# Flamingo block on one core: the experts' first tiles inside the last attention step, two routing groups, two banks for y, and 14 products that nothing reads

### Which function is being tuned?

```python
# x, ctx: (16, 128, 128); 16 heads of 8; 8 experts of 176 hidden units, the best 2 of each token, and a shared one
x = x + tanh(g_xattn[0]) * attention(layernorm(x), ctx, ctx, mask)     # softmax, w_q, w_k, w_v, w_out with biases
xf = layernorm(x).reshape(-1, 128)                                     # 2048 tokens
scores = softmax(xf @ gate_w.T)
_, idx = top_k(scores + gate_b, 2)
rw = zeros((T, 8)).at[arange(T)[:, None], idx].add(take_along_axis(scores, idx, -1))
h = silu((einsum('td,edh->teh', xf, w1) + b1) * (einsum('td,edh->teh', xf, w3) + b3))
y = einsum('te,ted->td', rw, einsum('teh,ehd->ted', h, w2) + b2)
z = silu((xf @ sw1 + sb1) * (xf @ sw3 + sb3)) @ sw2 + sb2
return x + tanh(g_ffn[0]) * (y + z).reshape(shape)
```

### What was edited?

- Routing groups: batches 0 to 7 and 8 to 15, in place of 0 to 3, 4 to 7 and 8 to 15. The first group is computed in the last step only; nothing of routing is left in steps 5 and 6.
- Layer 1 of tiles 0 and 1 stands inside the last attention step, as do their z3 copies; the gate of tile 0 stands in the middle of the first group's routing, that of tile 1 behind the division of batch 14. The banks of the ring are dealt in another order.
- y of the chunks alternates between two banks, and each is turned in place; the wait ahead of a chunk's first layer 2 product changes with it.
- The rest of the last pairs' work is spread over other tiles, `attn` has four slots, and the division of batch 15 stands ahead of the residual of pair 6 on VectorE.
- 11 products of 512 columns ahead of the first scores and 3 behind them, into banks that nothing reads before they are overwritten.

```diff
@@ -49,7 +49,7 @@
 MASKED = -(2.0 ** 60)
 QSCALE = float(DK) ** -0.5
 BF16_ONES = 1.0 + 0x3F80 / 2.0 ** 23
-ROUTED = slice(0, 4), slice(4, 8), slice(8, 16)
+ROUTED = slice(0, 8), slice(8, 16)
 ROUTE_STEPS = 23
 
 
@@ -73,9 +73,10 @@
         prob_banks = ctx.enter_context(nc.psum_tensor("prob_banks", [P, 2, 512], F32))
         qk_bank, in_bank, value_bank, out_bank = [
             ctx.enter_context(nc.psum_tensor(f"bank{k}", [P, 512], F32)) for k in range(4)]
-        z1_bank = [score_banks[:, 0, :], score_banks[:, 1, :], qk_bank[:, :]]
-        z3_bank = [in_bank[:, :], prob_banks[:, 0, :], prob_banks[:, 1, :]]
-        y_bank, yt_bank = value_bank, out_bank
+
+        z1_bank = [score_banks[:, 0, :], qk_bank[:, :], prob_banks[:, 0, :]]
+        z3_bank = [score_banks[:, 1, :], in_bank[:, :], prob_banks[:, 1, :]]
+        y_bank = [value_bank, out_bank]
 
         w_sb = sb("w_sb", [P, 4 * D])
         cols_sb = sb("cols_sb", [P, 5])
@@ -115,7 +116,7 @@
         probs = sb("probs", [P, PROB_RING, 2, G * P])
         values = sb("values", [P, 2 * P])
         recip = sb("recip", [P, H])
-        attn = sb("attn", [P, 2, D])
+        attn = sb("attn", [P, 4, D])
         attn_t = sb("attn_t", [P, 2 * P])
         x1 = sb("x1", [P, B, D])
         bn2 = sb("bn2", [P, 2, 6])
@@ -542,7 +543,9 @@
                 if pair_exists(j):
                     cut_weights(j)
 
-            cut_x(LAST_STEP - 3)
+            cut_x(4)
+            scale2(5)
+            normalise2(5)
 
             def cut_hidden(n):
                 pool.wait_ge(s_hid_hi, n + 1)
@@ -551,12 +554,13 @@
                                    ALU.subtract).then_inc(s_hid_lo, 1)
 
             def behind_attention(n):
-                for k, first in (5, 0), (6, 4), (7, 8):
+                for k, first in (6, 4), (7, 8):
                     if n == first:
                         scale2(k)
                     if n == first + 1:
                         normalise2(k)
-                    if n == first + 3:
+                for k, at in (5, 6), (6, 10), (7, 14):
+                    if n == at:
                         cut_x(k)
 
             for n in range(ALL_TILES - LATE_TILES):
@@ -649,6 +653,18 @@
                 act_e.dma_start(dst[:], src).then_inc(s_first, 16)
             act_e.wait_ge(s_first, N_FIRST)
             act_e.activation(tanh_g[:], cols_sb[:, 3:5], ACT.Tanh).then_inc(s_tanh, 1)
+
+            def copy_z3(n):
...
             for j in range(FIRST_STEP, LAST_STEP + 1):
                 if j == FIRST_STEP + 3:
@@ -670,18 +686,18 @@
                     copy_xn_t(j + 3)
                 if batch_exists(2 * j - 1):
                     copy_values(2 * j - 1)
-                if j == 5:
+                if j == LAST_STEP:
                     route_exp(0)
-                if j == 7:
-                    copy_weights(0, qk_bank)
                 if pair_exists(j):
                     weights_hi(j)
                 if batch_exists(2 * j):
                     exp(2 * j, 1)
-                if j == 7:
-                    route_exp(1)
+                if j == LAST_STEP:
+                    copy_z3(0)
                 if pair_exists(j - 3):
                     copy_xn2_t(j - 3)
+                if j == LAST_STEP:
+                    copy_z3(1)
                 if pair_exists(j + 3) and j + 3:
                     cut_qk0(j + 3)
                 if batch_exists(2 * j + 2):
@@ -697,21 +713,10 @@
                 if pair_exists(j - 3):
                     cut_x_hi(j - 3)
 
+            copy_weights(0, out_bank)
             act_e.activation(unused[:], half[:, 0:1], ACT.Silu)
             act_e.wait_ge(s_const, N_CONST)
             act_e.wait_ge(s_rest, 1)
...
@@ -727,39 +732,40 @@
             def copy_y(c):
                 act_e.wait_ge(s_layer2, TILES * (c + 1))
                 need(act_e, s_y_t, c)
-                act_e.activation(y_t[:], y_bank[:, :], ACT.Copy, scale=tanh_g[:, 1:2]).then_inc(s_y_sb, 1)
+                act_e.activation(y_t[:], y_bank[c % 2][:, :], ACT.Copy, scale=tanh_g[:, 1:2]).then_inc(s_y_sb, 1)
 
             def behind_attention(n):
                 if n == 0:
+                    copy_values(15)
+                if n == 1:
                     copy_attn_t(6)
-                    copy_values(15)
-                for k, first in (5, 0), (6, 4), (7, 8):
-                    if n == first + 2:
+                if n == 5:
+                    copy_attn_t(7)
+                if n == 7:
+                    copy_weights(1, out_bank)
+                for k, first in (5, 3), (6, 8), (7, 11):
+                    if n == first:
                         copy_xn2_t(k)
-                    if n == first + 3:
+                    if n == first + 1:
                         copy_logits(k)
                         cut_x_hi(k)
-                if n == 4:
-                    copy_attn_t(7)
-                if n == 8:
-                    copy_weights(1, out_bank)
-                if n == 12:
-                    route_exp(2)
-                if n == 21:
-                    copy_weights(2, out_bank)
+                if n == 14:
+                    route_exp(1)
                 if n == 23:
-                    copy_weights(3, out_bank)
+                    copy_weights(2, value_bank)
+                if n == 25:
+                    copy_weights(3, value_bank)
 
             for n in range(ALL_TILES + 2):
-                if n < ALL_TILES:
+                behind_attention(n)
+                if 2 <= n < ALL_TILES:
                     copy_z3(n)
-                behind_attention(n)
                 if 1 <= n <= ALL_TILES:
                     silu(n - 1)
                 if 2 <= n:
                     cut_hi(n - 2)
                 c, m = tile_of(n)
-                if c and m == LAG - 1 and c < CHUNKS:
+                if c and m == LAG and c < CHUNKS:
                     copy_y(c - 1)
             copy_y(CHUNKS - 1)
 
@@ -828,8 +834,8 @@
                 r = recip[:].rearrange("p (g h c) -> p g h c", g=2, c=1)
                 dve.reciprocal(r, t[:, :, :, DK:DK + 1]).then_inc(s_recip, 1)
                 dve.wait_ge(s_recip, b + 1)
-                need(dve, s_attn_t, b // 2)
-                dve.tensor_tensor(attn[:, b % 2].rearrange("p (g h d) -> p g h d", g=2, d=DK), t[:, :, :, 0:DK],
+                need(dve, s_attn_t, b // 2 - 1)
+                dve.tensor_tensor(attn[:, b % 4].rearrange("p (g h d) -> p g h d", g=2, d=DK), t[:, :, :, 0:DK],
                                   r.broadcast_to([P, 2, GROUP, DK]), ALU.mult).then_inc(s_attn, 1)
 
             def residual(k):
+            def gate(n):
...
             for j in range(FIRST_STEP, LAST_STEP + 1):
                 if batch_exists(2 * j - 2):
                     divide(2 * j - 2)
@@ -920,12 +936,8 @@
                     row_max(2 * j + 2, 0)
                 if j >= 0 and pair_exists(j + 3):
                     add_of_mask(j + 3)
-                if j == 5:
+                if j == LAST_STEP:
                     route(0, 0, 1)
-                if j == 6:
-                    route(0, 8, 14)
-                if j == 7:
-                    route(1, 0, 1)
                 if pair_exists(j - 2):
                     residual(j - 2)
                 if pair_exists(j + 4):
@@ -945,18 +957,14 @@
                     pad_k(2)
                     dve.memset(last_rows[:], 1.0).then_inc(s_ones, 1)
                     dve.memset(act_last[:], 0.0).then_inc(s_rest, 1)
-                if j == 6:
-                    route(0, 15, 22)
-                if j == 7:
-                    route(1, 2, 11)
+                if j == LAST_STEP:
+                    route(0, 2, 11)
+                    gate(0)
+                    route(0, 12, 22)
                 if batch_exists(2 * j + 3):
                     row_max(2 * j + 3, 0)
                 if j >= -1 and pair_exists(j + 3):
                     cut_qk1(j + 3)
-                if j == 5:
-                    route(0, 2, 7)
-                if j == 7:
-                    route(1, 12, 22)
                 if pair_exists(j - 2):
                     stats2(j - 2)
                 if batch_exists(2 * j + 3):
@@ -964,16 +972,7 @@
                     cut_max(2 * j + 3)
 
             divide(14)
...
+            gate(1)
             def weigh(n):
...
@@ -999,33 +998,32 @@
             def finish(c):
                 dve.wait_ge(s_y_t, c + 1)
                 x1_c = x1[:, 4 * c:4 * c + 4, :].rearrange("p n d -> p (n d)")
-                dve.tensor_tensor(x1_c, yt_bank[:, :], x1_c, ALU.add).then_inc(s_result, 1)
+                dve.tensor_tensor(x1_c, y_bank[c % 2][:, :], x1_c, ALU.add).then_inc(s_result, 1)
 
             def behind_attention(n):
-                if n == 1:
-                    residual(6)
                 if n == 2:
                     divide(15)
+                    residual(6)
                 if n == 3:
                     stats2(6)
-                if n == 5:
+                if n == 6:
```

(191 more changed lines are left out.)

21 lines of the change are left out of this document (1 added, 20 removed).

### What did one profiled run look like?

The page is one execution under the profiler, slowest core; times in us unless marked ns, Lnnn a source line. Parts: engine busy times, 40 slices in busy tenths (PEclk is TensorE's granted clock), DMA queues, the critical chain, the costliest instruction groups (busy, mean ns, idle before and its releaser), DMA issues.

```text
span 280.3 us, 5820 instructions
## 1 busy us (share of the span) xinstructions
PE 226.1 (81%) x2024; PEld 159.6 (57%) x2024; DVE 198.5 (71%) x388; ACT 167.5 (60%) x317; POOL 171.2 (61%) x193
## 2 busy tenths in 40 slices
PE   0638798877698987987676995987999999999963
PEld 0323455554475654655454774765778788878831
DVE  6465759887488879767547254489967899889970
ACT  2211264736276654566647264887679888888860
POOL 5884468766497663656429446464548776768640
PEclk9985569999799999899979699997999999999985
DMA  7187747373745635005213122203343234324301
GB/s 228 33 221 223 207 136 202 115 201 107 205 125 149 179 109 134 4 4 103 52 42 112 53 62 77 77 3 111 93 157 96 75 123 149 108 77 116 112 1 39
DMA packets 28662, 30.98 MB, mean 111 GB/s; under 512 B 4344, under 2 KB 20984, under 8 KB 28632
## 3 DMA queue, kind: packets, MB, share of 16 engines
q1 hardware_dynamic: 26848, 29.60, 36.3%
q10 hardware_dynamic: 760, 0.79, 1.1%
q0 software_dynamic: 1024, 0.21, 0.5%
HBM read 25.07 MB, written 4.26 MB: 105 GB/s over the span
## 4 chain that ended last, share of the span: by engine, by line
POOL 29%; PE 21%; issue 19%; DMA 9%; DVE 9%; SPq 9%; ACT 2%; POOLq 1%; DVEq 0%; ACTq 0%
POOL hid_lo L550 21%; DMA parts_scratch<-qk_parts 6%; SPq L359 4%; DVE neg_max L812 3%; POOL xn L483 2%; PE score_banks L1067 2%; PE score_banks L1091 2%; SPq L364 2%; DMA xin<-xc 1%; PE bank L1127 1%; DMA stack<-parts_scratch 1%; DVE stack L770 1%; PE bank L1266 1%; PE prob_banks L1067 1%; POOL stack L501 1%
## 5 line engine op out<-in xcount | busy, mean ns | idle before, releaser
L550 POOL TENSOR_TENSOR hid_lo<-xin,hid_hi 128x512 fp32r<-128x512 f32 x50 | 72.8, 1464 | 48.1 <-ACT hid_hi L725 46.7
L991 DVE SCALAR_TENSOR_TENSOR xin<-act,ecols_sb,weight_rows 128x512 f32<-128x512 f32 x44 | 47.9, 1088 | 9.8 <-POOL hid_lo L550 5.4
L812 DVE TENSOR_REDUCE neg_max<-score_banks 128x8 f32<-128x1024 f32 x32 | 39.0, 1218 | 16.7 <-PE score_banks L1091 16.6
L501 POOL DMA_DIRECT2D stack<-max_t x32 | 19.7, 616 | 31.8 <-ACT max_t L595 31.8
L602 ACT ACTIVATE probs<-prob_banks 128x1024 f32<-128x1024 f32 x32 | 32.4, 1013 | 10.4 <-PE prob_banks L1104 10.4
L725 ACT ACTIVATE hid_hi<-xin 128x512 fp32r<-128x512 f32 x52 | 32.5, 624 | 9.5 <-DVE xin L991 9.5
L975 DVE SCALAR_TENSOR_TENSOR stack<-score_banks,ecols_sb,stack 128x512 f32<-128x512 f32 (+1 forms) x35 | 26.1, 746 | 16.7 <-ACT stack L713 8.6
L713 ACT ACTIVATE stack<-prob_banks,ecols_sb 128x512 f32<-128x512 f32 x32 | 21.8, 682 | 16.6 <-PE prob_banks L1250 16.5
L720 ACT ACTIVATE act<-stack 128x512 f32<-128x512 f32 x48 | 30.0, 625 | 1.6 <-ACT weight_t L644 1.2
L1260 PE MATMUL bank<-hid_hi,we_hi 128*128 128x512 f32 x52 | 22.4, 431 | 4.0 <-ACT y_t L730 2.6
L1266 PE MATMUL bank<-hid_lo,we_hi 128*128 128x512 f32 x52 | 22.0, 423 | 2.0 <-POOL hid_lo L550 1.7
(11 more groups left out here) (142 smaller groups left out, 579.2 us busy)
## 6 DMA issues: line engine op xcount, KB each, us to landing
weight_rows<-routing_scratch SPq DMA_DIRECT2D x16, 256.0 KB, 3.3
parts_scratch<-qk_parts SPq DMA_DIRECT2D x7, 384.0 KB, 4.9
stack<-parts_scratch SPq DMA_DIRECT2D x14, 192.0 KB
we_in<-experts SPq DMA_DIRECT2D x7, 312.0 KB, 4.7
xin<-xc SPq DMA_DIRECT2D x8, 256.0 KB, 3.5
mask_in<-mk SPq DMA_DIRECT2D x8, 256.0 KB, 3.4
stack<-parts_scratch SPq DMA_DIRECT2D x14, 128.0 KB
weight_rows<-routing_scratch SPq DMA_DIRECT2D x8, 224.0 KB, 3.0
```

The lines of the kernel that those rows point to most:

```text
L550: pool.tensor_tensor(hid_lo[:, n % HID_RING], hid[:, n % HID_SLOTS], hid_hi[:, n % HID_RING], ALU.subtract).then_inc(s_hid_lo, 1)
L812: dve.tensor_reduce(neg_max[:, b % 2, :, 0, G * h:G * h + G], score_banks[:, :, :].rearrange("p g (h k) -> p g h k", h=G), AX.X, ALU.max, ...
L991: dve.scalar_tensor_tensor(hid[:, k], act_of(n), ecols_sb[:, 2, m:m + 1], rows_m, ALU.add, ALU.mult).then_inc(s_hid, 1)
```

### How fast was the old version?

| | |
|---|---|
| median of 3 runs | 281.31 us (280.01 to 281.53) |
| profiled execution, its own time | 282.19 us |
| its span | 280.3 us |
| TensorE busy | 226.1 us (81%) |
| VectorE busy | 198.5 us (71%) |
| GpSimd busy | 171.2 us (61%) |
| ScalarE busy | 167.5 us (60%) |
| mean granted clock of TensorE | 0.912 |

### What was predicted before the run?

The prediction took TensorE to limit the kernel once attention is over, with waits and low clock from 135 to 165 us. It summed 5 + 2 + 2 = 9 us to reach 272 us, range 265 to 279.

### What happened to the run time?

Change in run time: -3.7%.

| | before | after |
|---|---|---|
| median of 4 runs each | 280.66 us (278.46 to 281.53) | 270.38 us (268.16 to 270.84) |
| ratio | | 0.963, 95% interval 0.955 to 0.971 |
| span of the profiled execution | 280.3 us | 268.4 us |
| TensorE busy | 226.1 us | 225.1 us |
| mean granted clock | 0.912 | 0.93 |

The kernel is faster by 10.3 us. TensorE's work is the same but for the 14 added products; its idle and slow time is less. Ratios leave disturbed executions out, so that a ratio here can differ from that of two medians.

The account below looks back on a forecast made before the run.

Parts of the forecast that it names:

- the clock at the first scores: From 20 to 45 us, at clock 0.61, the 14 products were to keep the clock up: 2 us of up to 8.
- the first term: Between 134 and 192 us, behind attention: about half of 9.5 us of TensorE waits back, 5 us.
- four waits: TensorE's waits between 134 and 192 us: 2.32 + 2.26 + 3.04 + 1.84 = 9.5 us, about half expected back.
- The reason given for it: Two tiles inside the last attention step, early gates, batch 15's division before the residual: last pairs' layer norms start earlier.
- The cap by the weight rows: First tile's weight rows come no sooner, as eight batches are routed only in the last step; this caps the gain.
- The second bank for y: Before the second y: two banks let layer 2 go on, winning back a 1.84 us wait, counted within the 5 us.
- Routing out of steps 5 and 6: In attention steps 5 and 6, a routing operation of 2.01 us leaves the chain of waits: 2 us.
- both doubts: At the first scores: VectorE's row maxima alternate with TensorE's work, and whether so few products keep the clock up is open.

### Why was the prediction right in the time and wrong in half of its terms?

The prediction gave 272 us (265 to 279), faster at 0.90; measured were 270.38 us, 10.3 us less than before. Its sum was 5 us for waits between the first tiles, 2 us for routing and 2 us for the clock at the first scores. The gain came from the first tiles, the place of the first term, nearly alone, as far as the runs show.

**The main cause.** The work left over from the last pairs is spread over later tiles, and with it the transposes of their second layer norm stand later in TensorE's queue. Before, TensorE reached the transpose of pair 6 at tile 5, the same tile at which GpSimd normalises that pair behind the low part of another tile. TensorE waited 2.26 us, up to 154.57 us, with layer 1 of the following tiles behind it in its queue; so ScalarE and VectorE got no new tile, GpSimd no high part, and the products ran at the low level (0.43 us from one to the next in place of 0.23) from 155.9 to 162.4 us. GpSimd's normalising of pair 6, and TensorE's products behind the transpose, before:

```profile
152.63 1.88 POOL L483 TENSOR_SCALAR xn<-x,mv,rstd 128x128 f32<-128x128 f32 x2
```
```profile
155.08 0.39 PE L1261 MATMUL bank<-hid_hi,we_lo 128*128 128x512 f32 x1
155.31 0.39 PE L1266 MATMUL bank<-hid_lo,we_hi 128*128 128x512 f32 x1
...
156.28 0.63 PE L1250 MATMUL bank<-x_hi,we_lo 128*128 128x512 f32 x1
156.71 0.63 PE L1248 MATMUL score_banks<-x_hi,we_hi 128*128 128x512 f32 x1
```

A wait of the same kind came at pair 7, 3.04 us, up to 171.01 us; no low level followed it (the products behind it are 0.23 us apart). The Trainium skill says under "PSUM — Partial Sum Buffer", in the section "Engine vs sequencer instructions", that the queues of ScalarE, VectorE and GpSimd are strict FIFO and that matmuls start and complete in program order; the trace agrees, as nothing passed the waiting transpose in those 2.26 us. After the change the transposes come at tiles 7 and 10, and the waits are 0 and 0.24 us. From the last exponential of attention to the high part of tile 13 it takes 44.16 us in place of 55.89.

The kernel before with only the rest of the last pairs' work spread over later tiles took 268.31 us (ratio 0.968, 0.951 to 0.985) and 44.01 us over the same stretch: all of the gain, as far as the intervals tell. With nothing but the transposes of pairs 6 and 7 two tiles and one tile later, and their readers after them, the kernel took 273.37 us (ratio 0.986, 0.975 to 0.998). Its profiled execution, the slowest of five, took 47.77 us over the stretch, 8.1 of the 11.9 us, though GpSimd had finished pair 6 later than before (155.23 against 154.51 us). By the ratios these two transposes are 1.4% of the 3.2% that the whole spread won. The rest belongs to the other parts of it (pair 5, the output projection of pair 7, the division of batch 15 ahead of a residual, the order of leftover work and tile work on ScalarE and VectorE); which of these it is was not separated.

**The size of the first term.** The prediction added up four waits on TensorE's timeline, 9.5 us, and took half, 1.84 us of it for the second y, which lies behind this stretch; 3.2 us were left for the stretch itself. It gave 11.7 us. The two waits that went, 2.26 and 3.04 us, are 5.3 us; the first of the four, 2.32 us in front of the last weighted values, stands as it was in the kernel with the spread alone. So the stretch won more than twice the waits that went. Less time at the low clock is one part of that (the row from 135 to 165 us went from 0.83 to 0.94) and the rest of the spread another; that the other engines have to fill up again after a wait is likely, and was not measured by itself. The same trace row that gave the 0.83 said so, 30 us with only 19.6 us of full-speed work, and the prediction read that row but did not price it.

**The reason given for it.** The prediction named the two early tiles, the early gates and a division put ahead of a residual, by which the layer norms start earlier. With layer 1, copy and gate of the two tiles moved back behind attention the changed kernel took 269.32 us (ratio to the kernel before 0.974, 0.961 to 0.987), with tile 13 at 44.72 us behind attention: they are worth 0.56 us there, no more than executions differ by. The layer norms do start earlier (pair 6 is normalised by 151.21 us in place of 154.51), but with the two transposes alone set later the wait of pair 6 went while its layer norm came later than before: the place of the readers took the wait away.

**The cap by the weight rows.** The prediction had tile 0 weighed no sooner than before, for want of the router's weights, and that nearly held: 139.71 us against 140.45, after VectorE had stood 5.13 us waiting for the rows. That it caps the gain did not hold. Before, the high part of tile 0 followed only at 144.84 us, as ScalarE stood in front of the z3 copy of tile 2, whose product lay behind a transpose on TensorE; after, it came at 140.49 us.

**The second bank for y (1.84 us of the first term): nothing.** With one bank put back into the changed kernel TensorE's wait for the copy of y returned (1.58 us), and the kernel took 268.68 us (ratio to the kernel before 0.958, 0.952 to 0.964), with 83.90 us from tile 13 to tile 51 against 84.60 us. The three kernels with two banks took 84.60 to 85.23 us there, four with one 83.76 to 83.98 us; this is what the change gave back, and its cause is open. In tiles 13 to 20 VectorE sets the pace, with the routing steps between the tiles: most tiles come 2.58 us apart before and after, and VectorE is busy for 14.48 of the 15 us from 180 us on. TensorE has that time to spare.

**Routing out of steps 5 and 6 (2 us): about right alone, not separated in the whole.** Two groups put into the kernel before made it faster by 1.7 us (ratio 0.994, 0.990 to 0.999): in one execution 3.3 us won at the end of attention and 2.3 us given back by tile 13. In the change as a whole the last exponential came 1.0 us earlier, with two tiles' layer 1 inside the step; in the changed kernel with one bank for y, and in that without the 14 products, it came 2.7 and 4.1 us earlier. Yet the kernel with the spread alone, which keeps three groups and ends attention at 131.96 us, was in all as fast. What two groups add to the spread these runs don't show.

**The clock at the first scores (2 us): nothing that shows.** Without the 14 products the changed kernel took 269.85 us (ratio 0.967, 0.950 to 0.985). The first scores behind the products ran at the high level (0.40 us for eight), the next ones, 2.3 us later, at the low one (0.61 us), as in the kernel before. In one execution with the products (that with one bank for y) the high level held up to 27.5 us; from the first scores to the first exponential it took 33.91 - 21.23 = 12.68 us, against 13.2 us. In another (that with tiles 0 and 1 behind attention) the second scores, at 24.08 us, still ran at the high level, and the same stretch took 35.33 - 22.02 = 13.31 us. So two rounds of scores more at the high level brought half a microsecond and one brought nothing: VectorE's row maxima of 1.23 us alternate with the scores. What the high level would bring if it held up to 40 us no run shows. The prediction had named both doubts and still counted 2 us.

**What stayed.** The table loads of ScalarE for the routing's exponential, 2 x 1.28 us, stand before tile 12, where the high parts of tiles 11 and 12 are 4.61 us apart; before they stood behind tile 9, where those of tiles 9 and 10 were 4.75 us apart. So they lie inside the same stretch in both kernels and explain no difference. The Trainium skill gives in "ScalarE: Activation LUTs", section "What ACT_TABLE_LOAD costs", about 1.28 us for the load and about 1.38 us more for a drain. The load agrees; no drain of that length shows here, as the exponential starts at 171.19 us, right behind the load of 169.89 us.

That the total came out near the forecast is luck in part: the stretch of the first tiles gave 8.5 us more than the 3.2 us that were meant for it, and 2 us for the clock and 1.84 us for the bank that did not show, with 1 us of the 2 us for routing, stood in for over half of that.

### What carries over to other kernels?

In a queue that runs in order, put work that waits for another engine later than that engine can have it, not at the same step: before, reader and producer had the same tile number, and a distance of two tiles for one pair and one tile for the other took away two waits of together 5.3 us, and a kernel with that alone was 1.4% faster. Price a stretch by what it lacks to full speed (30 us for 19.6 us of work), not by the sum of the waits that the timeline names. And look at who sets the pace in the stretch before counting a wait on another engine: taking away 1.84 us on TensorE was worth nothing where VectorE, with its routing steps, needed 2.58 us for each tile.

### What did the runs show of the hardware that was not expected?

The clock column of a stretch can miss a low clock at the start of a run. In the kernel before with the spread alone the row from 20 to 45 us says 1.00, but the operations in it last as long as at the low level up to 38 us; from 39.14 us on they are short:

```profile
20.00:45.00 25.00, 19.93 (x221) 11.23 (x221) 16.84 (x34) 8.71 (x19) 15.32 (x21) 1.00 0.66 191
...
24.09 0.61 PE L1093 MATMUL score_banks<-stack 48*128 48x128 bf16 x8
...
42.10 0.40 PE L1093 MATMUL score_banks<-stack 48*128 48x128 bf16 x8
```

In that region the duration of a known operation is the surer sign, 0.61 us against 0.40 us for eight score products.
